# One scatter for the empty slots of 65 expert blocks, fewer constant matmuls at two hand-overs, and a reordered start

**Profile.** One profiled execution on the slowest core, in us unless ns is written; L12 is line 12 of the kernel. 1 busy time (PEld: TensorE's weight loads), 2 busy tenths in 40 slices (PEclk: granted clock), 3 DMA queues, 4 the chain that ended last, 5 costly groups with the idle time before them and its releaser, 6 DMA issues.

```text
span 830.9 us, 18587 instructions
## 1 busy us (share of the span) xinstructions
PE 686.2 (83%) x5072; PEld 460.0 (55%) x5072; DVE 593.4 (71%) x2296; ACT 435.5 (52%) x1518; POOL 464.1 (56%) x462
## 2 busy tenths in 40 slices
PE   2499999999999962879988777988799999999930
PEld 1245665566556652337756555755367777777620
DVE  5236899998999987616777778888357877778720
ACT  4357655656565621029867766674145555555500
POOL 0000445555455445804777777666717777777775
PEclk9889999999999985899999999899899999999975
DMA  8312499960000530222333333221042222222200
GB/s 261 91 27 53 129 186 174 162 100 20 16 20 19 201 139 16 58 47 65 88 80 80 77 71 77 70 63 29 2 112 78 77 80 75 74 75 75 77 20 0
DMA packets 90016, 65.68 MB, mean 79 GB/s; under 512 B 39481, under 2 KB 81380, under 8 KB 89684
## 3 DMA queue, kind: packets, MB, share of 16 engines
q1 hardware_dynamic: 72642, 46.35, 26.6%
q0 software_dynamic: 14656, 17.92, 7.5%
q10 hardware_dynamic: 2642, 0.52, 0.3%
HBM read 30.33 MB, written 33.24 MB: 77 GB/s over the span
## 4 chain that ended last, share of the span: by engine, by line
PE 36%; DVE 24%; ACT 12%; issue 10%; POOL 10%; DVEq 3%; ACTq 2%; DMA 1%; SPq 1%; POOLq 0%
PE ps_turn L778 10%; ACT norms L1456 6%; POOL second_rows L584 6%; POOL out L593 4%; PE ps_k L815 4%; PE ps_q L815 4%; DVE img L1363 3%; PE ps_conv L640 3%; DVE posf L1040 2%; PE ps_q L694 2%; DVE pick L1035 2%; PE ps_conv L798 1%; DVE img L1370 1%; PE ps_q L686 1%; PE ps_v L829 1%
## 5 line engine op out<-in xcount | busy, mean ns | idle before, releaser
L568 POOL DMA_INDIRECT slot_rows<-rows,posi x128 | 142.6, 1114 | 177.3 <-DVE rows L1048 141.3
L778 PE MATMUL ps_turn<-kc 128*128 128x512 f32 x416 | 219.4, 628 | 13.2 <-DMA slot_rows<-empty 5.2
L584 POOL DMA_INDIRECT second_rows<-img,ydst x160 | 159.1, 994 | 88.0 <-issue 45.7
L593 POOL DMA_INDIRECT out<-img,ydst x160 | 156.5, 978 | 66.5 <-issue 45.7
L1363 DVE SCALAR_TENSOR_TENSOR img<-b2s,img 64x64 f32<-64x64 f32 (+1 forms) x544 | 148.3, 283 | 61.0 <-issue 32.0
L1563 ACT COPY work<-wall 128x192 f32 x216 | 58.8, 349 | 76.6 <-issue 57.3
L778 PEld LDWEIGHTS ps_turn<-kc 128*128 128x128 f32 x416 | 69.9, 200 | 39.5 <-issue 33.3
L1456 ACT ACTIVATE norms<-norms 128x64 f32<-128x64 f32 x256 | 61.6, 243 | 45.4 <-DVE norms L1083 45.4
L1525 ACT ACTIVATE img<-img 128x64 f32<-128x64 f32 x160 | 56.8, 427 | 0.0
L1456 ACT ACTIVATION_READ_ACCUMULATOR norms<-norms 128x1 f32 x256 | 48.2, 188 | 0.0
L640 PE MATMUL ps_conv<-img,wtap 128*64 128x512 f32 x192 | 47.1, 643 | 0.4 <-issue 0.4
(11 more groups left out here) (249 smaller groups left out, 1396.0 us busy)
## 6 DMA issues: line engine op xcount, KB each, us to landing
second_rows<-empty SPq DMA_DIRECT2D x1, 10800.0 KB, 84.8
img<-second_rows SPq DMA_DIRECT2D x40, 270.0 KB, 2.9
wall<-experts SPq DMA_DIRECT2D x1, 6144.0 KB, 19.4
img<-slot_rows SPq DMA_DIRECT2D x96, 35.5 KB
second_rows<-img,ydst POOLq DMA_INDIRECT x160, 2.4
out<-img,ydst POOLq DMA_INDIRECT x160
img<-slot_rows SPq DMA_DIRECT2D x128, 17.8 KB
work<-x SPq DMA_DIRECT2D x4, 512.0 KB, 5.8
```

The lines of the kernel that those rows point to most:

```text
L568: nc.gpsimd.indirect_dma_start(slots, bass.IndirectOffsetOnAxis(posi[home(g)][:, t:t + 1], 0), rows[home(g)][:, t, :], None).then_inc(s_se ...
L584: nc.gpsimd.indirect_dma_start(slots1, bass.IndirectOffsetOnAxis(ydst[r][:, k:k + 1], 0), xin[r][:, k, :], None, bounds_check=last_slot, o ...
L593: nc.gpsimd.indirect_dma_start(out_rows, bass.IndirectOffsetOnAxis(ydst[r][:, k:k + 1], 0), xin[r][:, k, ACC:ROW1], None, bounds_check=las ...
L778: pe.matmul(ps_turn[:, :], ident, kc[:, 0:W], start=True, stop=True)
```

**Timings so far.**

| | before |
|---|---|
| median of 3 runs | 833.18 us |
| profiled execution, its own time | 832.6 us |
| span of that profile | 830.9 us |
| mean granted TensorE clock | 0.937 of full speed |
| TensorE busy | 686.2 us (83%) |
| VectorE busy | 593.4 us (71%) |
| ScalarE busy | 435.5 us (52%) |
| GpSimd busy | 464.1 us (56%) |
| constant matmuls (line 778) | 219.4 us of TensorE, 416 instructions |

**Task.**

```python
xn = x * scale + shift                                    # batch norm
y  = depthwise_conv3x3(xn, conv_w) + conv_b
h  = y @ lin_w.T + lin_b                                  # 4 x 4096 tokens of 64
h  = concat([cls_tok, h], axis=1)                         # 4 x 4097 tokens
q, k, v = split(layernorm(h) @ Wqkv + bqkv)
h  = h + ((q @ k.T / 8) * M) @ v                          # M[i, j] = 0.99 ** (i - j) for i >= j, else 0
z  = layernorm(h)
top2, idx = top_k(z @ Wr + br, 2)                         # 64 experts
gates = softmax(top2)
for e in range(64):
    out += combine[:, e] * (relu(z @ W1[e] + b1[e]) @ W2[e] + b2[e])
out = h + out
```

**Patch.** Start: the constants are loaded on two queues with semaphores of their own, so that the batch norm waits for its own four columns; the first image pass on ScalarE precedes the class token's roots; the class token's outer product, second turn, logit and routing are moved behind the first group's convolution. Middle: VectorE computes the 65 first empty slots as a column of 65 partitions, and one indirect DMA of GpSimd writes 64 empty rows (18,176 bytes) from each of 65 partitions of a prepared area, issued ahead of the last group's scatters; the loops that issued 65 single fills are gone. The constant matmuls between the groups and the units go from 18, 6 and 8 to 14 and 2, and those behind the last first-expert scatter from 4 to 1.

```diff
@@ -440,40 +449,27 @@
             eng.wait_ge(cls_step, max(CLS.index(n) for n in names) + 1)
 
 
-        PADS_SP, PADS_ACT = 28, 56
-
-        def pad_extents(eng, lo, hi, done):
-
-            at_once = 8
-            regs = [eng.alloc_register(f"pad{lo}_{k}") for k in range(at_once)]
-
-            def pad(at, n):
-                eng.load(regs[0:n], pad_row[0:1, bass.ds(at, n)])
-                for k in range(n):
-                    first = eng.snap(regs[k], min_val=0, max_val=SLOTS - HALF)
-                    eng.dma_start(slots[bass.ds(first, HALF)], empty[0:HALF, 0:ROW0]).then_inc(done, 16)
-            if hi - lo >= at_once:
-                with eng.Fori(0, (hi - lo) // at_once) as n:
-                    pad(n * at_once + lo, at_once)
-            if (hi - lo) % at_once:
-                pad(hi - (hi - lo) % at_once, (hi - lo) % at_once)
-
         block = ctx.enter_context(nc.Block())
 
 
         @block.sync
         def _(sp):
-            loads = [(kc[:], consts), (cl[:], cls_rows), (bn_s[:, 0:4], bn), (cw[:, 0:TAPS], conv_w),
-                     (cw[:, TAPS:TAPS + 1], conv_b), (linT[:], lin_w), (lb[:, 0:1], lin_b),
-                     (wq[:], wqkv), (bqr[:], bqkv_row), (wrs[:], wr), (brr[:], br_row)]
-            for dst, src in loads:
+            def load_x(q, n):
+                y = part_rows(n)
+                sp.dma_start(raw[q][:, y, :], x[q].rearrange("p (y x) -> p y x", x=IMG)[:, y, :]
+                             ).then_inc(x_in[q][n], 16)
+            sp.dma_start(bn_s[:, 0:4], bn).then_inc(bn_in, 16)
+            load_x(0, 0)
+            for dst, src in ((cl[:], cls_rows), (kc[:], consts), (wq[:], wqkv), (bqr[:], bqkv_row)):
                 sp.dma_start(dst, src).then_inc(consts_in, 16)
-            for q in range(PAIRS):
-                for n in range(PARTS):
-                    y = part_rows(n)
-                    sp.dma_start(raw[q][:, y, :], x[q].rearrange("p (y x) -> p y x", x=IMG)[:, y, :]
-                                 ).then_inc(x_in[q][n], 16)
-            sp.wait_ge(zeroed, 9)
+            load_x(0, 1)
+            for dst, src in ((wrs[:], wr), (brr[:], br_row)):
+                sp.dma_start(dst, src).then_inc(consts_in, 16)
+            for n in range(2, PARTS):
+                load_x(0, n)
+            for n in range(PARTS):
+                load_x(1, n)
+            sp.wait_ge(zeroed, 12)
 
             def shift(q):
                 for n in range(PARTS):
@@ -491,11 +487,8 @@
             sp.wait_ge(s_conv, 2 * GROUPS)
             sp.dma_start(wall[:], experts).then_inc(weights_in, 16)
 
-            sp.wait_ge(s_tbl, PADS)
-            pad_extents(sp, 0, PADS_SP, filled)
-
-            sp.wait_ge(filled, 16 * (PADS_ACT + 1))
-            sp.wait_ge(filled_pool, 16 * (EXT - PADS_ACT))
+            sp.wait_ge(filled, 16)
+            sp.wait_ge(padded, 16)
             sp.wait_ge(filled1, 16)
             sp.wait_ge(cls_sent, 16)
             for p in range(HOMES):
@@ -561,16 +554,30 @@
             nc.gpsimd.indirect_dma_start(slots, bass.IndirectOffsetOnAxis(cposi[0:B, 0:1], 0),
                                          crow[0:B, :], None).then_inc(cls_sent, 16)
 
+            def pad_ends():
+
+                pool.wait_ge(s_tbl, PADS)
+                pool.wait_ge(pads_set, 3)
+
+                nc.gpsimd.indirect_dma_start(
+                    slots, bass.IndirectOffsetOnAxis(pad_at[0:EXT, 0:1], 0),
+                    pad_rows.rearrange("p n c -> p (n c)"), None).then_inc(padded, 16)
+
             for g in range(GROUPS):
+                if g == GPP + 2:
+                    pool.wait_ge(s_conv, 2 * GPP)
+                    pool.memset(pad_rows, 0.0).then_inc(pads_set, 1)
+                    pool.wait_ge(pads_set, 1)
+                    pool.memset(pad_rows[:, :, DEST:DEST + 1], FAR).then_inc(pads_set, 1)
+                    pool.memset(pad_rows[:, :, RANK1:RANK1 + 1], FAR).then_inc(pads_set, 1)
+                if g == GROUPS - 1:
+                    pad_ends()
                 pool.wait_ge(s_rows, ROWS * (g + 1))
                 pool.wait_ge(s_pos, POS * (g + 1))
                 for t in range(TILES):
                     nc.gpsimd.indirect_dma_start(
                         slots, bass.IndirectOffsetOnAxis(posi[home(g)][:, t:t + 1], 0),
                         rows[home(g)][:, t, :], None).then_inc(s_sent[home(g)], 16)
-            pool.wait_ge(s_tbl, PADS)
-            pad_extents(pool, PADS_ACT, EXT, filled_pool)
-
             last_slot = pool.alloc_register("last_slot")
             pool.reg_mov(last_slot, SLOTS1 - 1)
             last_out = pool.alloc_register("last_out")
@@ -621,14 +629,29 @@
             pe.wait_ge(fold, 4)
             pe.matmul(ps_v[:, 2 * P:2 * P + C], wfT[:, 0:P], wfT[:, P:P + C], start=True, stop=True
                       ).then_inc(fold_mm, 1)
-            cls_after(pe, "kk", "vv")
-            pe.matmul(ps_k[:, 0:P], ck2[0:1, 0, :], ck2[0:1, 1, :], start=True, stop=True
-                      ).then_inc(cls_step, 1)
-            cls_after(pe, "hn2")
-            pe.transpose(ps_turn[0:C, 0:P], cb[:, 11, :], ident).then_inc(cls_step, 1)
-            cls_after(pe, "hn2T")
-            pe.matmul(ps_q[:, 0:E], ck2[0:C, 0, :], wrs[0:C, 0:E], start=True, stop=True
-                      ).then_inc(cls_step, 1)
+            def cls_outer(g):
+
+                if g == 0:
+                    cls_after(pe, "kk", "vv")
+                    pe.matmul(ps_k[:, 0:P], ck2[0:1, 0, :], ck2[0:1, 1, :], start=True, stop=True
+                              ).then_inc(cls_state, 1)
+                    cls_after(pe, "hn2")
+                    pe.transpose(ps_p[0:C, 0:P], cb[:, 11, :], ident).then_inc(cls_step, 1)
+
+            def cls_logit(g):
+
+                if g == 0:
+                    cls_after(pe, "hn2T")
+                    pe.matmul(ps_q[:, 0:E], ck2[0:C, 0, :], wrs[0:C, 0:E], start=True, stop=True
+                              ).then_inc(cls_step, 1)
+
+            def cls_ready(g):
+
+                if g == 0:
+                    cls_after(pe, "logitb")
+                    pe.wait_ge(cls_state, 2)
+                    pe.wait_ge(fold, 8)
+
             def taps(g):
                 if later(g):
                     pe.wait_ge(s_hT, g)
@@ -765,12 +788,10 @@
                 return g + ahead
 
             pe.wait_ge(bias_ok, 1)
-            cls_after(pe, "logitb", "state0")
-            pe.wait_ge(fold, 8)
             pe.wait_ge(setup_v, SETUP_V)
-            pipeline((0, taps), (1, values), (0, turn_h), (1, q),
+            pipeline((0, taps), (0, cls_outer), (1, cls_ready), (1, values), (0, turn_h), (1, q),
                      (1, scores), (3, ranks), (2, turn_hn2), (1, products),
-                     (2, router), (1, attend), (0, turn_hn))
+                     (2, router), (1, attend), (0, turn_hn), (0, cls_logit))
 
 
             def keep_busy(n):
@@ -778,14 +799,12 @@
                     pe.matmul(ps_turn[:, :], ident, kc[:, 0:W], start=True, stop=True)
             pe.wait_ge(s_hn2T, GROUPS)
             pe.wait_ge(s_pos, POS * GROUPS)
-            keep_busy(18)
+            keep_busy(14)
             pe.wait_ge(tbl_in_row, 16)
             for p in range(HOMES):
                 pe.wait_ge(s_sent[p], GROUPS // HOMES * TILES * 16)
-            keep_busy(6)
-            pe.wait_ge(filled, 16 * (PADS_ACT + 1))
-            pe.wait_ge(filled_pool, 16 * (EXT - PADS_ACT))
-            keep_busy(8)
+            pe.wait_ge(padded, 16)
+            keep_busy(2)
 
             def turn_unit(arrived, count_of, turned, copied):
                 def turn(n, r):
@@ -840,19 +859,20 @@
             keep_busy(4)
             for r in range(RING):
                 pe.wait_ge(a_sent[r], LAPS * UB * 16)
-            keep_busy(4)
+            keep_busy(1)
             units(pe, (0, turn_unit(b_in, arrived_b, b_turn, b_xT)), (1, hidden_b), (2, outs_b))
 
 
 
...
@@ -875,23 +893,8 @@
             v.tensor_tensor(bn_s[:, 6:7], bn_s[:, 5:6], bn_s[:, 2:3], ALU.mult).then_inc(setup_v, 1)
             v.wait_ge(setup_v, 3)
             v.tensor_tensor(bn_s[:, 7:8], bn_s[:, 1:2], bn_s[:, 6:7], ALU.subtract).then_inc(setup_v, 1)
-            v.tensor_copy(tri[:], kc[:, K_TRI:K_TRI + P]).then_inc(setup_v, 1)
-
-            v.wait_ge(zeroed, 17 + HOMES)
-            for b in range(2):
-                for near, first, d in ((0, 0, halves_of[b]), (0, 3, halves_of[1 - b]), (3, 6, halves_of[1 - b])):
-                    v.tensor_tensor(wtap[d, near:near + 3, b, :], linT[d, d].unsqueeze(1).to_broadcast([C, 3, C]),
-                                    cw[d, first:first + 3].unsqueeze(2).to_broadcast([C, 3, C]), ALU.mult
-                                    ).then_inc(setup_v, 1)
-            v.wait_ge(bias_mm, 1)
-            v.tensor_tensor(lb[:, 1:2], ps_o[:, 0:1], lb[:, 0:1], ALU.add).then_inc(bias_ok, 1)
-
-
-            def done(ins, name):
-                assert name in CLS
-                ins.then_inc(cls_step, 1)
-
...
```

(166 more changed lines are left out.)

24 lines of the change are left out of this document (1 added, 23 removed).

**Effect.** The edit saved 2.3% of the run time.

The changed kernel takes 814.49 us (median of 4, 813.74 to 815.05), the kernel before beside it 833.34 us: ratio 0.9773, 95% interval 0.9756 to 0.979. That is 18.9 us less, inside the range of 801 to 817 and 6.1 us above the point of 808.4. The profiled execution took 814.33 us with a span of 812.2 us.

What follows compares the result with a forecast made beforehand. The chain of waits runs through the work touched at all three places, with GpSimd bounding the units: 8 + 15.5 + 2.3 = 25.8 us, less about 1 us for the first groups' extra steps, gives 808.4 us; range 801 to 817.

Steps and rivals of the forecast that it cites:

- The start: First convolution at 17 to 20 instead of 26.06, bias near 25 instead of 33.1: 8 us, less about 1 for extra steps.
- the limit that I named as the last one: At the start: ScalarE's other image passes and the class token's second root end near 25, then it takes the bias.
- The hand-over: Between groups and units: slots complete at 353.5, first unit at 357 instead of 372.8; 15.5 us, passed on through GpSimd.
- the loads: Before the first unit: loads land some 2.9 us after slots are complete; two constant matmuls end about the same time.
- a term of 2.3 us: Between the layers of units: four constant matmuls take 5.20 us; now the load's 2.9 us end last, 2.3 us less.
- The rival: Empty-row scatter cut into 284-byte rows holds GpSimd 31 us; first unit 15 us later, about 839 us; slower 0.04.

**Why the prediction was right in sign and size, and 6 us too low.**

The prediction said 808.4 us from three terms: 8 us from a start that waits for less (less 1 us for extra steps in the first groups), 15.5 us from an earlier and shorter hand-over between groups and units, 2.3 us from fewer constant matmuls between the layers. Measured were 814.5 us.

**The main cause of the 18.9 us.** Three parts of like size make it. With the reordered start alone the kernel took 826.9 us, 6.6 less than before. With the single scatter of the empty rows added, and the constant matmuls still as before, it took 822.0, 4.8 less again. Fewer constant matmuls took it to 814.5, another 7.5. The spans of the profiled executions (830.9, 824.7, 818.2 and 812.2 us) give 6.2, 6.5 and 6.0, so which part is the largest cannot be read from these runs. Before the change, 24 of the 32 constant matmuls at the hand-over ran while the fills were still landing, and 8 behind the last fill took 8.58 us on the critical path. TensorE's timeline of the kernel before:

```profile
336.46 22.53 PE L778 MATMUL ps_turn<-kc 128*128 128x512 f32 x48 [3.47 <-DVE rows L1048]
...
364.24 8.58 PE L778 MATMUL ps_turn<-kc 128*128 128x512 f32 x16 [5.25 <-DMA slot_rows<-empty]
372.65 0.60 PE L798 MATMUL ps_conv<-kc,img 128*65 128x128 f32 x4
```

With the fills gone and the old counts, all 32 ran in one row up to 359.65 us, though the slots had been complete at 345.5. With the new counts the first unit began at 350.7, 5.3 us after the slots were complete.

**The start: 7 us forecast, about 5 of them from the start itself.** I expected the first convolution at 17 to 20 us and the groups 7 us earlier in all. It began at 21.6. The shifted copy of the first quarter took 11.7 us from issue to landing, because SyncE had by then issued all eight quarters of the image, 4 MB, ahead of it. With the second pair's 2 MB issued behind the copies, all copies landed in 3.2 to 5.8 us, the convolution began at 17.2 and ScalarE took the bias at 25.7 instead of 28.4. So the limit that I named as the last one, ScalarE's image passes and roots until 25 us (25.8 measured), was the limit only once those loads were out of the way. The Trainium skill, on the page "DMA: Bandwidth & Descriptors", section "Queues, rings and completion order", says that the DMAs of SyncE share one ring on each DMA engine and that descriptors are consumed in ring order. By that rule the copy starts behind the loads issued ahead of it, and the trace agrees: 11.7 us behind them, at most 5.8 us without the second pair's. ScalarE's own limit is in turn a wait: in the changed kernel it sat idle for 6.2 us ahead of the class token's second root, which stands in front of the last four image passes:

```profile
20.53 0.29 ACT L1453 ACTIVATE cs<-cs,epsf 128x1 f32<-128x1 f32 x1 [6.19 <-DVE cs L905]
20.73 5.03 ACT L1463 ACTIVATE img<-work,bn_s 64x1024 f32<-64x1024 f32 x4
```

No run moved that root.

The lead at the last slots was 7.4 us in the profiled execution of the change, which looks like the 7 of the forecast, but the agreement is luck. The last convolution was 4.9 us earlier. The other 2.5 us lie in the stretch from there to the last slots, which took 53.9 us in this execution and 56.4 in the one before the change. In two other traces of programs that are alike up to that place it took 55.8 us (in two more 53.9 and 54.0), and the lead at the last slots was 5.0 and 4.7 us. TensorE mostly waits for VectorE there, and its granted clock falls at another moment in each run: from 310 to 320 us it was 0.67 in the changed kernel, and 0.50 in both runs that took 55.8 us. That the clock makes the stretch long or short is argued from this and was not tried.

**The hand-over: the step that failed.** I forecast the first unit 15.5 us earlier, which is itself a small slip (372.8 less 357 is 15.8), and let the whole lead pass on to GpSimd's first send. Only 11.2 us arrived in the profiled execution of the change. In the two traces with the longer stretch ahead of it the same hand-over gained 13.3 and 13.0 us, so 2 of the missing 4.3 us go with the 2 us that the start had got by luck. Start and hand-over together brought the first send 17.6 to 18.6 us forward in the three, and 22.5 was forecast.

Two steps of it were wrong. The first unit came nearly when forecast (350.7 us; 357 less the start's 7 us is 350) by two errors that offset each other. The slots were complete earlier than I had reckoned, since I added 2.1 us of landing to the end of the last scatter, and it counts from its start (0.96 us earlier). But from complete slots to the first unit it took 5.3 us and not 3.5: the 2.9 us for "the loads" belong to one load of 270 KB in the second layer, while here SyncE reads the addresses of a unit and issues four loads, 3.0 to 3.9 us for each unit, before the last of them can land. In all five traces with two or five constant matmuls behind that wait this took 5.2 to 5.4 us.

The second step is the restart behind it. Before the change 11.1 us lay between the first unit's transposes (372.65) and the first send (383.73); in the changed kernel it was 14.5. The first send needs three units in the pipeline, and the loads of the second and third are issued one unit after the other. Before, the 8.58 us of constant matmuls hid that row of issues. Once they were gone TensorE waited for rows: in the changed kernel's profile for the first and the second unit, in others for the third too. TensorE's timeline of the changed kernel:

```profile
350.67 0.65 PE L817 MATMUL ps_conv<-kc,img 128*65 128x128 f32 x4 [3.11 <-DMA img<-slot_rows]
351.16 1.11 PE L799 MATMUL ps_turn<-kc 128*128 128x512 f32 x2
353.72 1.11 PE L817 MATMUL ps_tok<-kc,img 128*65 128x128 f32 x4 [1.45 <-DMA img<-slot_rows]
354.63 1.91 PE L799 MATMUL ps_turn<-kc 128*128 128x512 f32 x2
```

The clock adds to it: TensorE idled in three pieces (1.4, 3.1 and 1.45 us), and the granted clock from 350 to 358 us was 0.62. With the old counts, where neither wait exists, the restart took 11.0 us, so waits and clock together cost 3.4 us. How they share it differs by execution. Where three more constant matmuls kept the granted clock at 1.00, the restart took 13.3 us, with a wait for the third unit's rows until 359.5. In the two traces that are alike up to here and had a clock of 0.91 and 0.88 it took 12.5 and 12.6. So the waits cost 1.5 to 2.3 us and the half clock 1.2 to 2.0.

**Between the layers: a term of 2.3 us that was about half a microsecond in the traces.** The first unit of the second layer did begin sooner (2.9 us after the last landing, not 5.2), but at half the clock: 1.12 us for transposes that take 0.44, 1.71 for a constant matmul that takes 0.86, and 0.76 for the next transposes. That is 1.85 us given back of 2.3. The first matmuls of the experts began 7.2 us after the last landing, before the change 7.6. In all eight traces it is 7.6 to 8.5 us with four constant matmuls there (mean 8.1) and 7.1 to 8.0 with one (mean 7.5). From the landing to the end the changed kernel took 227.5 us, the one before 227.9; the means are 228.4 with four and 227.9 with one, and each set spreads by 0.7 to 1.2 us. Against this stands the time of the kernel with four constant matmuls put back there: 817.2 us, 2.7 more than with one. Of the 2.8 us that its profiled span is longer, 1.8 had arisen ahead of the landing, where the two programs are alike, and 1.0 behind it. So about half a microsecond is the estimate from the traces, and what makes up the rest of that run's time is open. The run meant to remove the half clock by filling the idle time ahead did not remove it.

**The rival did not come.** The way to a slower end was a scatter cut into rows of 284 bytes, which would have held GpSimd for 31 us. It held it for 0.96 us, and the blocks landed 10.3 us after the issue, within the last eight row scatters.

**What to carry to other kernels.**

When a wait on the critical path is shortened, look at what stood in its shadow. Constant matmuls that ran inside a longer wait cost nothing that the trace shows; once that wait was gone they stood on the critical path, and those behind the wait had stood there all along. Here their new counts were one of three like parts of the gain. Price a pipeline's restart by as many units as it needs before its first output, with the issue time of each unit's loads, not by the landing of the first load. Issue a copy that the next step needs ahead of loads that nobody needs yet: here 2 MB ahead of it made its landing 11.7 us instead of at most 5.8. And before a stretch of one profile is called right, look at the same stretch in other runs that are alike up to there: here one stretch alone differed by 2 us, and the next one made up for it.

**What the runs showed of the hardware that was not expected.**

- One indirect DMA that writes 18,176 bytes from each of 65 partitions took GpSimd 0.96 us, the same as one that writes 284 bytes from each of 128; the bytes show only in the landing, 10.3 us against a median of 2.6 us for all of GpSimd's scatters to these slots.
- The same instructions reached the last slots of the groups anywhere from 328.7 to 331.4 us. In the three traces that are alike up to the first send, that send came at 365.1, 365.5 and 366.1 us: where the clock was lower in the last groups (0.50 from 310 to 320 us) it was higher in the first units (0.91 and 0.88 from 350 to 358 us), and the other way round in the changed kernel's profile (0.67 and 0.62). Why these go together was not tried.
